# Attention scores added and maximised head by head on VectorE, with a new order of all parts

## The edit

Each score bank is no longer evicted by one instruction over three heads. Each of the 12 heads has a VectorE instruction of its own, which adds the edge term to the bank's raw score, scales by a negative factor, writes the result, and keeps its row minimum, the negated maximum that the exponential takes as its bias. So the four-head maxima (L868) are gone. The scores stand negated and the exponential has a scale of -1. The edge term has to be in the units of the raw scores: beta and the mask are multiplied by `UNSCALED` for the first layer, and for the last GpSimd multiplies the adjacency tile in the part `aturn`. The exponentials of group c wait for the group's own four heads. A score bank is released by the head of the third group. The five order strings are new throughout (they are left out here).

```diff
+UNSCALED = {GAT: WS * WS * HD ** 0.5, GRAPHORMER: WS * WS * D ** 0.5}
...
 # signals_of
-        return ["scored"] * HPC + (["sums"] * (C + 2) if layer == GRAPHORMER else [])
+        return ["scored"] * H + (["sums"] * (C + 2) if layer == GRAPHORMER else [])
...
 # release_of
-    return RELEASE[name], step, j if name == "scores" else 0
+    return RELEASE[name], step, HPC * (C - 1) + j if name == "scores" else 0
...
 # GpSimd, aturn
+                    if layer == DIG_B:
+                        nc.gpsimd.tensor_scalar(A[s][:, 0], A[s][:, 0], UNSCALED[GRAPHORMER], None,
+                                                ALU.mult).then_inc(done[s]["edged"], 1)
...
 # GpSimd, scores: partial sums of group c
-                    wait_for(pool, r, s, "scored", step, HPC - 1)
                     for c in range(C):
                         some = slice(HPC * c, HPC * (c + 1))
+                        wait_for(pool, r, s, "scored", step, HPC * c + HPC - 1)
...
 # ScalarE, exp
-                    wait_for(act, r, s, "scored", step)
+                    wait_for(act, r, s, "scored", ("scores", layer, g), HPC * c + HPC - 1)
...
                         last = nc.scalar.activation(T[s][:, g, h], T[s][:, g, h], ACT.Exp, bias=MX[s][:, g, h:h + 1],
-                                                    accum_out=SM[s][:, g, h:h + 1])
+                                                    scale=-1.0, accum_out=SM[s][:, g, h:h + 1])
...
 # VectorE
                     edge = B0[s] if layer == GAT else A[s]
-                    scale = (1.0 / HD ** 0.5 if layer == GAT else 1.0 / D ** 0.5) / (WS * WS)
-                    heads = T[s][:, i].rearrange("p (c h) k -> p c h k", h=HPC)
-                    for h in range(HPC):
-                        wait_filled(v, r, s, step, h)
-                        nc.vector.scalar_tensor_tensor(
-                            out=heads[:, :, h, :], in0=bank_of(r, s, step, h)[:, 0:D].rearrange("p (c k) -> p c k", c=C),
-                            scalar=scale, in1=edge[:, i, :].unsqueeze(1).broadcast_to((P, C, P)), op0=ALU.mult,
-                            op1=ALU.add).then_inc(done[s]["scored"], 1)
-                elif name == "exp":
-
-                    g, c = i
-                    some = slice(HPC * c, HPC * (c + 1))
-                    wait_for(v, r, s, "scored", ("scores", layer, g), HPC - 1)
-                    nc.vector.tensor_reduce(MX[s][:, g, some], T[s][:, g, some], AX_X, ALU.max,
-                                            negate=True).then_inc(done[s]["scored"], 1)
+                    if layer == GRAPHORMER:
+                        wait_for(v, r, s, "edged", ("aturn", DIG_B, None))
+                    for n in range(H):
+                        c, h = n // HPC, n % HPC
+                        if c == 0:
+                            wait_filled(v, r, s, step, h)
+                        nc.vector.tensor_tensor_reduce(
+                            T[s][:, i, n], bank_of(r, s, step, h)[:, c * P:(c + 1) * P], edge[:, i], scale=-1.0 / UNSCALED[layer],
+                            scalar=3.0e38, op0=ALU.add, op1=ALU.min,
+                            accum_out=MX[s][:, i, n:n + 1]).then_inc(done[s]["scored"], 1)
...
```

More of the change, by code:

```diff
@@ L114 @@
     "tensor":
-        "320140000011132231213242443403011000002200411113001000223112020222111313133010210000222220200000"
-        "1111113000110110110000002",
+        "120430000011333212121422443400311000002002411113103001220021200222113131132310010020022222000000"
+        "1111113000111010110000002",
     "vector":
-        "0w3202414013w2043ww1w14320000ww001w1110002112231124w0103203230ww22120w10330w10w01233w020w12w1124"
-        "w0w001w01033322213w32120ww0020441211033113w00w0010210w102202w21w10000202012101010101011w30001211"
-        "0000112101011011",
+        "w002w21410w3012434w3w134w200w0w1001210234110100w20w322w1001w02w1030w12332032w411021ww1w10w030w20"
+        "w20321321203w00210w21101133w0320001w0201102w0221w100002w0011010101021011230w0201110111012011011",
     "scalar":
-        "12043ww0w0432423110w00ww011100023200213031114244111w02232w00w22123033000w110230330w1021412w03100"
-        "w01011w22220330122210121031331w31w01240w022w022w21120040110101w00301221000010000011203",
+        "ww0214w030w2w1421340030w000313031120220011114241422110ww02023221w3003300w021103303w240112113w010"
+        "02w2012102003132w2214302101113w33120w10202w2w02211w0200141001w100021231000010000011320",
     "pool":
-        "402024313104011320w002ww1w0132100202ww11010012202002101110031110",
+        "20041213043214010w3020ww1w0131020202ww13101001220002101121001110",
     "sync":
-        "w30241wwww0ww123www4ww000111w0222www133302ww1302www01w01",
+        "w0w2w1ww43ww013w2400ww0w111w022w2ww133302ww1w320ww0w1w01",
 }
@@ L130 @@
     "tensor":
-        "232031121221010303304343121231321122240441443343142232332121414410404232342432233301002004404203"
-        "343443232020021010343403043344412113110010314404004343131132121404014104400023224221121420010110"
-        "404242243232010120210011134330332",
+        "203231121221100033043343112231321122204441443314342232332211144104404323422432233310000204420403"
+        "433443322200210010443303043344421113110031010404404433311312121400414104400032224221142120010110"
+        "044422243232101020210011143330332",
     "vector":
[L135 to L138, removed]
+        "302022240130411342421232303434324122243122332340232442142431131324310224003323403414043403203304"
+        "233443410343003203044224241302313014143404020101041434410344002041104413414100033043203144221204"
+        "001131212100240021400110101202204320241434111300423021130121224323213011132011221231213310431",
     "scalar":
-        "034100124134420321003143313113442311121240334404224103414021123024003143211420442422400342223230"
-        "144001033021402013223413011420432203100303301140333434120011214413201312433402412203104331421141"
-        "44122014440402311223200243124230440130233142104420322020023312000101342233431130423",
+        "043412004113420100323143133131123144211204334402424100431412130224002311143420424243422240023231"
+        "040401033201240110321243130422230403103003043103314334210101244113201232014334242104333011412141"
+        "41044124204401122233020232344132340014302014441222032020231020031001432324311033432",
     "pool":
-        "003232201143323232214114343312204434343320220404423310040404431331010034421101010042442121140032"
-        "212121103",
+        "003232201134323232214114343324210434343320220404430132040404431331010041421010100234442121102302"
+        "124121103",
     "sync":
@@ L151 @@
     "tensor":
-        "203231112220010133303414322231123212104444143343142223332121141440404223342342233130000204440204"
-        "433343322200020143104430302334441113113010104440030334413121201140014410440023222241122100011100"
-        "22223032111202000111033333222332211121133333223321121122113333332222233323332222333333333323",
+        "203231121220011030343433222311232021114414443134342332232111241044044332422432233310020004440204"
+        "433343322002021041304403304233443111110301014004043344313121211004410140044302242221122111000100"
@@ L155 @@
+        "22232320112020100113310333222332211121133333132321112122233333312222233333322222333332333333",
     "vector":
[L156 to L159, removed]
@@ L160 @@
-        "3323",
+        "320020220341412324121230334443423222413202331324432124204243113313201042323423340144004043233304"
+        "243434103420303302430442124140233304134400012410104143410304042031410144141403030320302120444210"
+        "410311221010204020141101301220240202011132332131000110122232321303111202212313201311312312223231"
+        "112123332332122323332232122323323333122322333333333323233332333",
     "scalar":
-        "043002411314204030231313413121432341121140434304002244114311222304001312143242042442240032422313"
@@ L163 @@
-        "440001013304022041322331011342224000331334000310132343411100213143421023312202444130330414211414"
-        "041221440144023112232320032213303042011120220320020321320001021233333112332113122331313131233111"
-        "213321322033223222333223322223231333333333323",
+        "043004214113420020311343131324432131001121434304014224014304211032241311234204422444230422023213"
+        "040410103031240120142312330432420200310340330310413233224100121221314431201303440410334314121141"
+        "410421424044330211223322002123313200012204123002202331200000133221333112332311123133213313131211"
@@ L166 @@
+        "233211322033223223322322332221323333332333333",
     "pool":
-        "003230221134233232421114343321204434433032242004423310040404341331010044120110100224213110023212"
-        "21131032322113332322233323233313323",
+        "003023221341233322124114343322044344313320220404430132040044341331010043421101100022211140230221"
+        "21113332221313323202233312323333233",
     "sync":
-        "20103444243121400030423201114130432122021023331321323233",
```

(21 more changed lines are left out.)

## The program it belongs to

```python
# first layer, per graph
scores = jnp.einsum('bhqd,bhkd->bhqk', q, k) / jnp.sqrt(HD)
scores = scores + beta * adj
scores = jnp.where(adj > 0, scores, -9000000000000000.0)
probs = softmax(scores, axis=-1)
out = jnp.einsum('bhqk,bhkd->bhqd', probs, v)
x = x + out
...
# last layer
a = jnp.einsum('bnhd,bmhd->bhnm', q, k) * D ** -0.5 + adj
pad_mask = jnp.all(a == 0, axis=-1)          # such rows come out as zeros
a = softmax(where(pad_mask, -inf, a))
o = jnp.einsum('bhnm,bmhd->bnhd', a, v) @ Wo.T + bo
x = x + o
```

## The kernel as it stood

| what | value |
|---|---|
| timed runs | 2841.44 us median (2839.28 to 2843.2) |
| profiled execution, first to last instruction | 2827.8 us |
| TensorE busy (PE) | 2684.8 us, 95% |
| VectorE busy (DVE) | 2458.8 us, 87% |
| ScalarE busy (ACT) | 1940.5 us, 69% |
| GpSimd busy (POOL) | 1410.7 us, 50% |
| mean granted TensorE clock | 0.991 |

### Its profile

How to read it: one execution, slowest core, us unless ns; L and a number is a source line. 1 busy time by engine, 2 the same in 40 slices (tenths; PEclk the granted TensorE clock), 3 DMA queues, 4 the chain that set the end, 5 groups by cost and what they waited for, 6 DMA issues and landing times. The chain is left out here.

```text
span 2827.8 us, 85379 instructions
## 1 busy us (share of the span) xinstructions
PE 2684.8 (95%) x32384; PEld 2018.8 (71%) x32384; DVE 2458.8 (87%) x6758; ACT 1940.5 (69%) x6754; POOL 1410.7 (50%) x2331
## 2 busy tenths in 40 slices
PE   5789999999999999999999999999999999999996
PEld 4567777777777777777777777777777777777764
DVE  7878888889888888889889889888899889888885
ACT  7557676676677776676676776776776676766653
POOL 1745554554544554554554544554555544544553
PEclk9999999999999999999999999999999999999998
DMA  7322332233232332332233332333233233332320
GB/s 204 103 50 54 58 66 56 57 65 60 52 65 55 58 65 56 56 66 58 55 65 61 55 61 60 59 60 58 57 63 65 49 62 62 57 58 54 56 40 23
DMA packets 546322, 175.69 MB, mean 62 GB/s; under 512 B 513664, under 2 KB 545664, under 8 KB 545664
## 3 DMA queue, kind: packets, MB, share of 16 engines
q1 hardware_dynamic: 536704, 157.64, 30.2%
q10 hardware_dynamic: 9216, 12.59, 1.3%
HBM read 31.72 MB, written 12.58 MB: 16 GB/s over the span
## 5 line engine op out<-in xcount | busy, mean ns | idle before, releaser
L991 PE MATMUL bank<-w_hi,ht 128*128 128x384 f16 x3840 | 1041.9, 327 | 0.3 <-DVE t L920 0.3
L991 PE MATMUL bank<-ht,w_hi 128*128 128x128 f16 x9216 | 823.7, 220 | 41.7 <-DMA ht<-qk 34.0
L991 PEld LDWEIGHTS bank<-ht,w_hi 128*128 128x128 f16 x9216 | 722.7, 98 | 117.0 <-issue 66.9
L991 PE MATMUL bank<-ht,w_lo 128*128 128x128 f16 x4608 | 800.1, 220 | 0.0
L991 PE MATMUL bank<-w_lo,ht 128*128 128x384 f16 x1920 | 627.5, 327 | 0.0
L729 ACT ACTIVATE t<-t,few 128x128 f32<-128x128 f32 x1536 | 595.9, 398 | 7.7 <-POOL qk L602 1.9
L991 PEld LDWEIGHTS bank<-w_hi,ht 128*128 128x128 f16 x3840 | 379.4, 99 | 229.8 <-issue 3.5
L991 PEld LDWEIGHTS bank<-ht,w_lo 128*128 128x128 f16 x4608 | 453.7, 98 | 0.0
L588 POOL TENSOR_TENSOR h<-h,row 128x384 f32<-128x384 f32 x256 | 258.2, 1009 | 173.7 <-DVE h L970 173.6
L593 POOL TENSOR_TENSOR few<-few,powers 128x1 f32<-128x1 f32 x256 | 141.5, 553 | 380.8 <-DVE few L828 380.5
L720 ACT ACTIVATE qk<-bank 128x256 f16<-128x256 f32 x576 | 210.1, 377 | 167.5 <-PE bank L991 167.4
(11 more groups left out here) (123 smaller groups left out, 5398.8 us busy)
## 6 DMA issues: line engine op xcount, KB each, us to landing
x<-in_x_dram SPq DMA_DIRECT2D x64, 192.0 KB, 2.3
out_dram<-h ACTq DMA_DIRECT2D x64, 192.0 KB, 1.9
ht<-qk SPq DMA_TRANSPOSE x384, 2.8
w_hi<-in_weights_dram SPq DMA_DIRECT2D x9, 576.0 KB, 5.0
w_lo<-in_weights_dram SPq DMA_DIRECT2D x8, 576.0 KB, 5.3
adj<-in_adj_dram SPq DMA_DIRECT2D x64, 64.0 KB, 2.2
row<-in_rows_dram SPq DMA_DIRECT2D x1, 1920.0 KB, 9.7
row<-in_rows_dram SPq DMA_DIRECT2D x1, 1536.0 KB, 10.9
```

What stands on the lines that cost most here:

```text
L991: m = nc.tensor.matmul(out, a, b, start=(first and n == 0), stop=(last and n == 3 * len(left) - 1))
```

## Expected

The prediction took TensorE as the bound, 2684.8 us busy plus 143.0 us of waits, with VectorE's changed work fitting its slack. Shorter waits were to gain about 9 us: 2832 us, range 2806 to 2858.

## Measured

The edit cost 6.1% of the run time.

The changed kernel takes 3013.23 us (median of 4 runs, 3011.64 to 3015.66) beside 2840.36 us for the kernel before on the same chip: ratio 1.0609, interval 1.0594 to 1.0624. It is slower by 6%, and outside the predicted range of 2806 to 2858 us. The profiled execution took 3011.64 us, its span is 3009.7 us.

What follows compares the result with a forecast made beforehand.

Steps and rivals of the forecast that it cites:

- TensorE sets the pace, and its work stays: TensorE over the whole span: 2684.8 of 2827.8 us busy, no matmul added or removed; only 143.0 us of waits can move.
- The price of the fused instructions: On VectorE: 1536 fused instructions cost 590 us, or 465 without the accumulator read, against 494.6 us of evictions and maxima removed.
- VectorE's slack being eaten: Strongest contrary case: unhidden reads add 95 us on VectorE, a quarter lands as TensorE waits, giving 2865 us; slower had chance 0.27.
- The new order can use that to take part of the waits: Five engines' order: earlier exponentials let it shorten TensorE's waits, a small gain of about 9 us.
- the transposes by DMA behind VectorE's low halves: TensorE's steady waits, mostly for these (26.3 us); no harm to the end as long as they don't come later.
- The banks held longer: Score banks: each held until the ninth to twelfth instruction, about 3 us, where the first was free after 0.55 us.
- The earlier exponentials: First four heads' exponentials start after four short instructions (about 1.5 us), not four evictions and a maximum (about 2.9 us).

## Review

### Why the prediction was wrong

The main cause of the 6% is the new order: it puts VectorE's instructions with two SBUF inputs under GpSimd's additions of rows of biases, where they stand still. With memsets of nearly the same length in place of these additions the kernel took 2861.87 us, and not 3013.23.

**TensorE sets the pace, and its work stays: right, but this bounds the time only from below.** The prediction read 143.0 us of TensorE's waits as what could move, and only downwards or by a quarter of VectorE's extra work. The waits nearly doubled, to 284.2 us, and TensorE's busy time rose by 40.7 us. A TensorE that is busy for 98% of the steady stretch (491.49 of 500 us) is bound by its matmuls only as long as everything else stays on time; after the change it was busy for 462.19 of the same 500.

**The price of the fused instructions: mis-sized.** The prediction put 590 us (303 ns plus 81 ns for the accumulator read, 1536 times), or 465 us if the reads were hidden, in place of the 494.6 us of evictions and maxima. In the trace the twelve of a layer follow each other every 0.21 us, with the reads hidden: 1536 x 0.21 = 323 us. With the changed instructions in the order of before, VectorE's busy time fell by 135.6 us. So the term had the wrong sign where the prediction feared 95 us more, and was too small where it allowed 29 us less. The loss did not come the way that was feared, to 2865 us by VectorE's slack being eaten: in the steady stretch VectorE was busy for 445.20 of 500 us before and for 419.73 after.

**"The new order can use that to take part of the waits": the step that failed.** The prediction counted the order as a chance to win and gave it no price of its own. The instructions of before in the new order took 3027.19 us (ratio 1.0683), as much as the whole change; the changed instructions in the old order took 2885.49 us (1.018). The prediction also watched another path, the transposes by DMA behind VectorE's low halves. TensorE's wait for these fell from 41.0 to 30.3 us.

**What in the order costs it.** In the new order VectorE's instructions that read two SBUF tiles fall under GpSimd's additions of rows, and wait for them: the residual add takes 1110 ns on average where it took 570, the sum of the two masked halves of a directed layer's scores 543 where it took 302, the low half behind the last layer's mix 1081 where it took 558. Some of them lie in the chain between TensorE's Gram matrix and its transposes, for which TensorE waits 88.4 us instead of 24.9. The main cause is shown by replacing the additions by memsets of nearly the same length (0.91 us for 1.04), which write the same tiles and read nothing: the residual add is back at 562 ns and the kernel at 2861.87 us, ratio 1.0091 instead of 1.0609. That the memsets are short pieces does not explain it: 56 of the 64 residual adds meet them, and none of these takes more than 560 ns. The Trainium skill, page "SBUF — State Buffer", section "Who interferes with whom", states that a VectorE instruction with two SBUF inputs contends with a GpSimd instruction that reads SBUF, and not with one that only writes it. The traces agree with both halves. Summed over VectorE's instructions, the time beyond the usual length of their groups is 35.8 us before the change, 159.3 us after it and 22.1 us with the memsets, none of it in instructions that overlap most with a memset.

**The banks held longer: not seen where it was feared.** TensorE's waits for VectorE's scores are 0.2 us in the changed kernel and 1.2 us with the old order put back. At one instruction every 0.21 us a bank's last head is done after about 1.9 to 2.5 us, where the prediction had about 3. With the old order, and the last layer's scores put behind another stream's normalization, they are 31.1 us (from 400 to 2650 us): there the normalization had to wait itself, and the scores came later.

**The earlier exponentials: no gain shown.** In the new order the fused instructions, with GpSimd's multiplication and the earlier exponentials, are worth 0.7% (ratio 1.0609 against 1.0683); in the old one they cost 1.8%. Why they cost there was not settled: putting the last layer's scores behind the normalization, which was to remove it, made it 2908.54 us instead of 2885.49.

What remains of the new order without the standing still is some 0.9%. In the trace with memsets two of TensorE's waits are far above those of before: for the adjacency's load (42.0 us; 9.5 before) and for the transposed probabilities (41.7; 10.4). That is read from the trace and was not tried.

### What to carry to other kernels

A change that comes with a new static order of five engines is two changes: price the order by itself, by running the old instructions in it. Before two engines are re-timed against each other, list which of VectorE's instructions read two SBUF tiles and which of GpSimd's read SBUF, and ask whether the new order makes them coincide; the maximum of a group beside its median shows the price even in a trace where it hardly happens. Instructions that leave an engine less busy can still make a fixed order slower: VectorE was busy for 135.6 us less with the fused ones in the old order, and the kernel took 1.8% longer.

### What was not expected of the hardware

A two-input VectorE instruction under one of GpSimd's additions waits to about the addition's end, and the profile shows that as a longer instruction and not as idle time. In the changed kernel most of the lengthened ones end about 0.41 us (384 columns) or 0.15 us (128 columns) after an addition's end. The residual add of the kernel before shows it once, in the view of one line (count, then minimum, median and maximum in ns):

```profile
L909 DVE TENSOR_TENSOR x<-t,x x64: 557/558/1351, 57.3 to 2712.5; 128x384 f32<-128x384 f32 x64
```

All but one of the 64 took 557 to 560 ns, and that one, which met an addition, 1351; in the changed kernel 1066 ns is the median.

Fused instructions on banks (one input in PSUM, one in SBUF) showed no such lengthening. Few of them meet an addition in the changed kernel, 31 of 1536, and none of these takes more than 291 ns; the mean of all is 284 to 285. Their accumulator reads of 82 ns don't hold up the next instruction, which starts at the same time as the read.
